# One expert's weights loaded as f32 straight into SBUF instead of through a bf16 copy in DRAM

## The edit

The bf16 copies lose their first 1024 rows (expert 0); the cast runs over 112 pieces, 8 per iteration from i = 1 to 14. At i = 15 GpSimd loads expert 0's f32 weights with DMAs that cast into SBUF, w1 after the last key projection (`t_k`) and w2 after the last value projection (`t_v`). SyncE no longer loads weights. Indices and bounds of the gathers shift by one expert.

```diff
-NPRE = 64
+NPRE = 56
...
-    w1b_d = nc.dram_tensor("w1b", [8192, 2048], BF16).ap()
-    w2b_d = nc.dram_tensor("w2b", [8192, 2048], BF16).ap()
+    w1b_d = nc.dram_tensor("w1b", [7168, 2048], BF16).ap()
+    w2b_d = nc.dram_tensor("w2b", [7168, 2048], BF16).ap()
...
-                    if i == 15:
-                        sp.wait_ge(d_pre, 16 * 2 * NPRE)
-                        sp.wait_ge(t_k, 32)
-                        for j in range(4):
-                            sp.dma_start(out=w1q[0][:, j * 4096:(j + 1) * 4096],
-                                         in_=w1g_d[j * 128:(j + 1) * 128, :]).then_inc(d_w1f[j], 16)
-                        sp.wait_ge(t_v, 64)
-                        for j in range(4):
-                            sp.dma_start(out=w2q[0][:, j * 4096:(j + 1) * 4096],
-                                         in_=w2g_d[j * 128:(j + 1) * 128, :]).then_inc(d_w2f[j], 16)
...
                 def precast(n0, n1):
                     for n in range(n0, n1):
-                        m = n // 2
+                        m = 8 + n // 2
                         src, dst = (w1_d, w1b_d) if n % 2 == 0 else (w2_d, w2b_d)
-                        g.dma_start(out=dst[m * 128:(m + 1) * 128, :],
+                        g.dma_start(out=dst[(m - 8) * 128:(m - 7) * 128, :],
                                     in_=src[m * 128:(m + 1) * 128, :]).then_inc(d_pre, 16)
 
                 for i in range(1, 18):
                     O, Rr = i - 1, i - 2
+                    if i == 15:
+                        g.wait_ge(t_k, 32)
+                        for j in range(4):
+                            g.dma_start(out=w1q[0][:, j * 4096:(j + 1) * 4096].rearrange("p (c n) -> p c n", c=2),
+                                        in_=w1_d[j * 256:(j + 1) * 256, :].rearrange("(p c) n -> p c n", c=2)).then_inc(d_w1f[j], 16)
+                        g.wait_ge(t_v, 64)
+                        for j in range(4):
+                            g.dma_start(out=w2q[0][:, j * 4096:(j + 1) * 4096].rearrange("p (c n) -> p c n", c=2),
+                                        in_=w2_d[j * 256:(j + 1) * 256, :].rearrange("(p c) n -> p c n", c=2)).then_inc(d_w2f[j], 16)
                     if has(O):
...
-                    if i <= 13:
-                        precast((i - 1) * 10, min(i * 10, 2 * NPRE))
+                    if i <= 14:
+                        precast((i - 1) * 8, i * 8)
...
-                weights_end = g.to_reg(4095)
+                weights_end = g.to_reg(3583)
...
-                chained(ve.tensor_scalar(out=wof, in0=es, scalar1=512.0, scalar2=float(BIG),
+                chained(ve.tensor_scalar(out=wof, in0=es, scalar1=512.0, scalar2=float(BIG - 512),
```

## The computation

```python
sa, ca, ga, sb, cb, gb = modulation(c, wmod)
h = layernorm(x) * (1 + ca) + sa
x = x + ga * attn(h)              # per core 2048 tokens, D=1024, 4 heads
h = layernorm(x) * (1 + cb) + sb
gate = top2_softmax(h @ router_w.T)
for e in range(8):
    out += gate[:, e:e+1] * (gelu(h @ w1[:, e]) @ w2[e])   # 1024 -> 2048 -> 1024
x = x + gb * out
```

## The kernel as it stood

| what | before |
|---|---|
| time, median of 3 runs | 1725.65 us (1716.99 to 1805.82) |
| profiled execution, its own time | 1732.8 us |
| span of its slowest core (of all eight) | 1731.3 us (1696.9 to 1731.3) |
| TensorE busy | 1355.5 us, 78% |
| VectorE / ScalarE / GpSimd busy | 37% / 26% / 27% |
| GpSimd's DMA queue, share of 16 engines | 66.0% |
| chain that ended last: TensorE / DMA | 51% / 34% |
| of it, loads of `xres` / stores of `xres` | 16% / 11% |

### Profiler output for the unedited kernel

The page is one execution under the profiler, slowest core; times in us unless marked ns, Lnnn a source line. Parts: engine busy times, 40 slices in busy tenths (PEclk is TensorE's granted clock), DMA queues, the critical chain, the costliest instruction groups (busy, mean ns, idle before and its releaser), DMA issues.

```text
span 1731.3 us, 25730 instructions; the slowest of 8 cores (1696.9 to 1731.3 us)
## 1 busy us (share of the span) xinstructions
PE 1355.5 (78%) x8907; PEld 780.8 (45%) x8907; DVE 638.2 (37%) x1731; ACT 455.4 (26%) x891; POOL 465.0 (27%) x524
## 2 busy tenths in 40 slices
PE   1248589568786588669769629999999999999995
PEld 1114234224342244224334316666676766676763
DVE  0004355445464355445455352322322322223230
ACT  1114244334243343334244101111111111121210
POOL 4000210122011211122011233444454545353511
PEclk9968799789888799888889759999999999999998
DMA  9997599899999899999994553279149514636412
GB/s 179 173 178 124 99 128 125 132 137 126 133 142 140 120 129 138 131 134 117 135 149 157 170 180 122 51 229 271 37 99 307 156 26 86 195 61 204 89 26 49
DMA packets 59773, 233.15 MB, mean 135 GB/s; under 512 B 25437, under 2 KB 25821, under 8 KB 49408
## 3 DMA queue, kind: packets, MB, share of 16 engines
q0 software_dynamic: 50720, 196.46, 66.0%
q1 hardware_dynamic: 8928, 35.04, 7.0%
HBM read 415.54 MB, written 109.12 MB: 303 GB/s over the span
## 4 chain that ended last, share of the span: by engine, by line
PE 51%; DMA 34%; DVE 5%; another core or an unknown queue 3%; issue 3%; POOL 2%; ACT 0%; DVEq 0%; POOLq 0%; SPq 0%; ACTq 0%
PE R L744 19%; DMA xres<-x 16%; DMA y<-xres 11%; PE O L763 9%; PE R L520 8%; PE SA L763 5%; PE SB L763 5%; DMA xrows<-row,posi 4%; DMA wo<-wmod 2%; PE R L527 2%; PE T L514 2%; POOL xres L381 1%; DMA wo<-WoutT 1%; DVE h2T L951 1%
## 5 line engine op out<-in xcount | busy, mean ns | idle before, releaser
L886 ACT ACTIVATE heT<-R 128x512 bf16<-128x512 f32 x184 | 108.7, 597 | 583.8 <-PE R L744 529.4
L744 PE MATMUL R<-hT2a,wqk 128*128 128x256 bf16 x1536 | 172.2, 275 | 12.1 <-DVE hT2a L1218 12.1
L520 PE MATMUL R<-wqk,hT 128*128 128x512 bf16 x512 | 152.5, 459 | 33.5 <-DMA wqk<-WqkT 17.2
L389 POOL DMA_INDIRECT xrows<-row,posi x32 | 32.3, 1011 | 519.0 <-DVE posi L1122 464.3
L744 PEld LDWEIGHTS R<-hT2a,wqk 128*128 128x128 bf16 x1536 | 151.4, 99 | 33.4 <-issue 12.3
L744 PE MATMUL R<-hT2b,wg 128*128 128x256 bf16 x1408 | 155.5, 273 | 0.0
L744 PEld LDWEIGHTS R<-hT2b,wg 128*128 128x128 bf16 x1408 | 137.8, 98 | 18.3
L508 PE MATMUL SA<-v,kd 128*128 128x512 bf16 x60 | 25.7, 428 | 149.6 <-DVE U L933 149.6
L520 PE MATMUL R<-wv,hT 128*128 128x512 bf16 x512 | 122.6, 389 | 16.2 <-DMA wv<-WvT 16.2
L520 PE MATMUL R<-wg,hT 128*128 128x512 bf16 x512 | 120.3, 384 | 17.8 <-DMA wg<-WgT 17.8
L527 PE MATMUL R<-wo,ogT 128*128 128x512 bf16 x512 | 120.1, 389 | 14.6 <-DMA wo<-WoutT 10.5
(11 more groups left out here) (206 smaller groups left out, 2194.6 us busy)
## 6 DMA issues: line engine op xcount, KB each, us to landing
w1b<-w1t POOLq DMA_DIRECT2D x64, 512.0 KB
w2b<-w2t POOLq DMA_DIRECT2D x64, 512.0 KB
xln<-x SPq DMA_DIRECT2D x16, 512.0 KB, 30.5
xres<-x SPq DMA_DIRECT2D x16, 512.0 KB
y<-xres SPq DMA_DIRECT2D x16, 512.0 KB
wo<-wmod POOLq DMA_DIRECT2D x8, 768.0 KB, 86.0
wo<-wmod POOLq DMA_DIRECT2D x8, 512.0 KB, 23.0
wqk<-WqkT POOLq DMA_DIRECT2D x8, 512.0 KB, 44.6
```

What stands on the lines that cost most here:

```text
L389: g.indirect_dma_start(out=rows_d, out_offset=bass.IndirectOffsetOnAxis(posi[:, 2 * (Rr % 2) + t:2 * (Rr % 2) + t + 1], 0), in_=row[Rr % 2 ...
L520: mm = pe.matmul(bank, hT[:, k * 128:(k + 1) * 128], w[:, k * 2048 + off:k * 2048 + off + 512], start=(k == 0), stop=(k == 7))
L744: mm = pe.matmul(R[fp % 2][:, u * 256:(u + 1) * 256], w1q[q][:, w0:w0 + 128], hT2[q][:, k * 256:(k + 1) * 256], start=(k == 0), stop=(k == 7))
L886: act.activation(out=heT[:, fp * 512:(fp + 1) * 512], in_=R[fp % 2], func=AF.Gelu).then_inc(a_he, 1)
```

## Timing with the edit

The edit saved 3.6% of the run time.

The change took the kernel from 1724.8 us to 1666.62 us (medians, four runs each); the ratio is 0.9641, 95% interval 0.959 to 0.9692, or about 62 us of 1724.8.

A forecast was written before the change was run, and what follows sets the result against it. It took the full DMA engines to bound most of the attention phase, through the store and load of `xres`. 97 - 5 - 18 = 74 us gained gave 1652 us, between 1625 and 1692, with chance 0.86 of faster by over 2%.

The forecast's parts named there:

- Two pieces fewer are worth 7.5 us an iteration (55.5 to 48), 97 us over 13.: Attention phase, full chunks: dropping two of ten cast pieces takes a chunk from a mean of 55.5 to 48 us.
- The estimate of 4.6 us a piece: Full attention chunks: about 56 us of DMA, less about 10 us for other transfers, makes about 4.6 us a cast piece.
- The 10 us that the estimate set aside: Full attention chunk: about 10 us of its 56 us of DMA estimated for its other four 0.5 MB transfers.
- 1 us on top of 47 us of DMA work: Attention chunk with eight pieces: about 47 us of DMA, taken as 48 us of chunk time.
- Computing needs 43 us, so DMA stays the limit.: Attention chunks: DMA falls to about 47 us, still just above the 43 us that computing needs.
- The fourteenth iteration, which now casts as well, gives 5 us back.: Fourteenth attention chunk: now casting, it goes from 43 to 48 us, a loss of 5 us.
- The load of expert 0 on GpSimd's queue costs 18 us.: End of attention: 16 MB f32 load, some 47 us, ahead of last scatters and modulation weights; 18 us charged.
- a DMA share of 0.64 there as room: Stretch of expert 0's load: engines only 0.64 busy, though transfers queue behind the load; 18 us charged.
- The other side: Attention phase: store-and-load loop of `xres` keeps 55 us, only the 5 and 18 us losses arrive, about 1749 us; no own chance.
- the forecast sum was 74 us: Whole kernel: 97 us gained in 13 chunks, less 5 and 18 us, makes 74 us gained.

## Review

### Why the prediction was right

It said 1652 us, 1625 to 1692, and faster by over 2%; measured were 1666.62 us and 3.6%. The main cause of the gain is the one it gave: **with eight instead of ten cast pieces (DMAs that each write 512 KB of the bf16 copies) beside an iteration of the attention phase, the DMA work that bounds the iteration shrinks, and 13 iterations took 46.7 us each instead of 54.8, 105.7 us in all.** What shows it is the kernel with the change in which only the hand-out was put back to ten pieces an iteration: its iterations with ten pieces took 55.5 us again, the three with two pieces or none 42 to 44, and in all it took 1.0072 times the time of the kernel before (1.0032 to 1.0112), although it casts and loads the same bytes as the change. Over the first 14 iterations it was 11 us faster than the kernel before; handing all 128 pieces out evenly, with nothing left out, gave 32 us there; the change, which does both, 100. What is left out of the cast pays in full only when it is taken from the full iterations.

Term by term:

- *Two pieces fewer are worth 7.5 us an iteration (55.5 to 48), 97 us over 13.* Measured were 8.1 us (54.8 to 46.7) and 105.7. The estimate of 4.6 us a piece was near: two pieces in 8.1 us make 4.05 us each, and by the 24 pieces that these 13 iterations lost in all (128 to 104) it is 4.4. The 10 us that the estimate set aside for an iteration's other transfers stood in no row. I had put 1 us on top of 47 us of DMA work; the iterations took 46.7, and the engines were busy 0.92 to 0.95 of that.
- *Computing needs 43 us, so DMA stays the limit.* Near enough: iterations with few or no pieces took 40.0 us in the kernel before and 42.3 to 43.9 with ten pieces an iteration put back. With eight pieces an iteration is 3 to 7 us above that floor; no run took a further piece out, but I'd expect it to bring the full 4 us once at most.
- *The fourteenth iteration, which now casts as well, gives 5 us back.* Measured 5.6 us (40.0 to 45.6).
- *The load of expert 0 on GpSimd's queue costs 18 us.* **This was the mis-sized term: the stretch from iteration 15, where the load is issued, to the first expert matmul grew by 31.7 us, from 74.7 to 106.4.** The mechanism named was there: a row scatter behind the load on GpSimd's queue took 44.47 us to land, and VectorE stood behind that scatter. The size was not: I had read a DMA share of 0.64 there as room. But the load reads twice as many bytes and the cast now ends one iteration nearer: the share became 1.00 for 72 us. With ten pieces an iteration put back, so that casting was over by iteration 12, the f32 load alone made the stretch 99.3 us: about 25 us where I charged 18. Casting up to iteration 14, which I had left out here, brought the other 7. Taken the other way round, with the load from the bf16 copy again and everything else as changed, the stretch was 92.0 us, which gives 17 us to the casting and 14 to the load; but there the casting cost its time through SyncE, which waits for the last pieces before it issues that load, a wait that the change doesn't have. The two don't add, so the 31.7 us can't be split between them in one way.
- *The other side: the loop of store and load keeps its 55 us, since the engines are still full whenever it asks.* It did not. The engines stayed nearly full (0.92 to 0.95 on the eight cores over the 13 iterations, instead of 0.96 or 0.97), yet the stores in the chain of waits took 14.9 us in the mean instead of 23.4 (the loads 28.6 instead of 30.0). The loop was also not the only chain before: in three of the full iterations the kernel before waited for a row scatter of 22.8 to 26.2 us on GpSimd's queue instead, and they took as long. So the price of a piece did not hang on this one loop. Whether the engines themselves or the memory behind them set the pace at which the pieces go, no run separates.

The two errors, 9 us too little gained and 14 too little lost, nearly cancelled, and that was luck: the forecast sum was 74 us, the profiled spans fell by 71 on the mean of the cores, the timed runs by 62.

On the loop: the Trainium skill, "DMA: Bandwidth & Descriptors", section "Issuing engines are not separate DMA queues", says that DMAs started by SyncE, ScalarE or GpSimd all run on the same 16 DMA engines and interleave there. The traces agree: SyncE's 512 KB store of `xres` took 13.5 to 42.6 us in the chain of waits before, beside ten cast pieces of GpSimd's, and 9.8 to 27.2 us beside eight.

### What to carry to other kernels

Work that is spread under a DMA-bound loop is to be counted per turn: bytes left out pay only in the turns that are full. With ten pieces in each full turn and idle engines at the end, leaving 16 pieces out was worth 11 us of the loop, less than the new load behind the loop cost; on top of an even hand-out it was worth 68 (720.6 to 652.3 us). Before background work is moved later, or another transfer put behind it, read which short transfers share its queue and who waits for them: a low mean DMA share in that stretch says what the stretch held before, not what it will hold. And a hand-out that is even up to the last turn leaves its backlog in front of whatever comes next, here 7 to 24 us, by what had to wait for it.

### What was not expected of the hardware

The f32 load that casts into SBUF filled the engines and yet landed little: with 93% of the engines' time on its queue, 8 MB of bf16 and what stood beside it moved at 173 GB/s at a share of 1.00, where the bf16 load of the kernel before ran at 402 to 422 GB/s and landed its 1024 KB pieces in medians of 9.6 and 11.8 us. These rates count bytes as they land, and the f32 load reads two for each, so its reading went at no more than about 346 GB/s; how much of the gap is the bytes and how much the cast, no run separates. The 512 KB store of `xres` on SyncE's queue took 36.62 and 34.54 us when it was issued right behind an 8 MB load on that queue; one with no such load ahead of it took as much as 42.56 us in the kernel before.
